# Projection of v moved to the relative-score stage of a decoder block, by 128-token tiles of a stored normalised x, with one small denominator per group

## The edit

v is no longer projected in `phase_project`. The normalised x of each group goes to a new scratch tensor in HBM. `phase_relate` reads it back by tiles of 128 tokens without regard to sequences (25 tiles), transposes, splits and projects them, between the 20 units of relative scores. The split Wv and the bias stay in SBUF for that. The relative scores have one set of four PSUM banks in place of two. In `phase_project` the denominator becomes one accumulation of 16 rows x 400 for each group, with one reciprocal; a matmul with a 0/1 matrix then spreads it to 128 rows for each of the four head groups. The projections of q and k have two PSUM banks in place of three, the numerator two in place of one.

```diff
@@ phase_project, sync
+                def store_xn(g):
+                    sp.wait_ge(xn_ok, GB * (g + 1))
+                    sp.dma_start(xn_d[rows(g)].rearrange("b t d -> t b d"), xn[:]).then_inc(st_xn, DMA)
...
+                    if not (isinstance(g, int) and g + 1 >= NG):
+                        store_xn(g + 1)
                     sp.wait_ge(mo_ok, HG * (g + 1))
                     sp.dma_start(mem_d[rows(g)].rearrange("b p f -> p b f"),
                                  mo.rearrange("p b g t -> p b (g t)")).then_inc(st_m, DMA)
-                    sp.wait_ge(v_ok, GB * (g + 1))
-                    sp.dma_start(v_d[rows(g)].rearrange("b t d -> t b d"), v_sb[:]).then_inc(st_v, DMA)
@@ phase_project, vector
+                def over_den(g):
+                    dve.wait_ge(dadd_ok, g + 1)
+                    nc.vector.reciprocal(rden, rden).then_inc(drec_ok, 1)
+                    dve.wait_ge(drec_ok, 3 * g + 1)
+                    if not first(g):
+                        dve.wait_ge(bc_ok, g * HG)
+                    nc.vector.tensor_copy(rden_hi[:], rden).then_inc(drec_ok, 1)
+                    dve.wait_ge(drec_ok, 3 * g + 2)
+                    nc.vector.tensor_tensor(rden_lo[:], rden, f32(rden_hi[:]), ALU.subtract).then_inc(drec_ok, 1)
...
-                    nc.vector.reciprocal(den[:, o % 2, :], den[:, o % 2, :]).then_inc(drec_ok, 1)
@@ phase_project, tensor
-                def value(g, par, b):
...
-                    for c in range(DC):
-                        last = mm3(nc, p_mm[0:T, n % 3, :], (xnt_hi[par][:, c, toks], xnt_lo[par][:, c, toks]),
-                                   (w_hi[:, 2, c, :], w_lo[:, 2, c, :]), c == 0, c == DC - 1)
+                def denominator(g):
+                    pe.wait_ge(sglo_ok, (g + 1) * HG)
...
+                    for o in range(HG):
+                        last = mm3(nc, p_den[0:NH, 0:GT], (z_hi[:, o, :], z_lo[:, o, :]), (sg_hi[:, o, :], sg_lo[:, o, :]),
+                                   o == 0, o == HG - 1)
+                    last.then_inc(den_ok, 1)
+                def over_den(g, o):
+                    pe.wait_ge(drec_ok, 3 * (g + 1))
                     if o or not first(g):
+                        pe.wait_ge(bcev_ok, g * HG + o)
+                    nc.tensor.matmul(p_bc[:, 0:GT], spread[:, o, :], rden_lo[:], start=True, stop=False)
+                    nc.tensor.matmul(p_bc[:, 0:GT], spread[:, o, :], rden_hi[:], start=False, stop=True).then_inc(bc_ok, 1)
@@ phase_relate, sync
+                def load_xn(t):
+                    if t < NV:
+                        if t >= 2:
+                            sp.wait_ge(t_ok, t - 1)
+                        sp.dma_start(xn[t % 2][:], xn_f[t * P:(t + 1) * P]).then_inc(ld_xn[t % 2], DMA)
...
+                for t in range(2):
+                    load_xn(t)
+                for t in range(NV):
+                    for e in units(t):
+                        if e % (QS // QB) == QS // QB - 1:
+                            store_rel(e // (QS // QB))
+                    sp.wait_ge(v_ok, t + 1)
+                    sp.dma_start(v_f[t * P:(t + 1) * P], v_sb[t % 2][:]).then_inc(st_v[t % 2], DMA)
+                    load_xn(t + 2)
@@ phase_relate, vector
+                for t in range(NV):
+                    for e in units(t):
+                        read_out(dve, nc.vector.tensor_copy, 1, rv_ok, e)
+                    if t + 1 < NV:
+                        norm_lo(t + 1)
+                    dve.wait_ge(vm_ok, t + 1)
+                    if t >= 2:
+                        dve.wait_ge(st_v[t % 2], DMA * (t // 2))
+                    nc.vector.tensor_tensor(v_sb[t % 2][:], p_v[t % 2][:], bv_row[:], ALU.add).then_inc(v_ok, 1)
@@ phase_relate, tensor
+                def value(t):
+                    pe.wait_ge(lo_ok, t + 1)
+                    if t >= 2:
+                        pe.wait_ge(v_ok, t - 1)
+                    for c in range(DC):
+                        last = mm3(nc, p_v[t % 2][:], (xnt_hi[t % 2][:, c, :], xnt_lo[t % 2][:, c, :]),
+                                   (wv_hi[:, c, :], wv_lo[:, c, :]), c == 0, c == DC - 1)
+                    last.then_inc(vm_ok, 1)
...
+                norm_t(0)
+                for t in range(NV):
+                    for e in units(t):
+                        relate(e)
+                    if t + 1 < NV:
+                        norm_t(t + 1)
+                    value(t)
```

More of the change, by code:

```diff
@@ L492, in phase_project @@
         w_raw = sb("p1_w_raw", [P, 2, DC, D])
-        w_hi = sb("p1_w_hi", [P, 3, DC, D], F32R)
-        w_lo = sb("p1_w_lo", [P, 3, DC, D], F32R)
+        w_hi = [sb(f"p1_w_hi{n}", [P, DC, D], F32R) for n in range(2)] + [wv_hi]
+        w_lo = [sb(f"p1_w_lo{n}", [P, DC, D], F32R) for n in range(2)] + [wv_lo]
         bqk = sb("p1_bqk", [P, 2, HG])
-        bv_row = sb("p1_bv_row", [P, D])
-        zm_hi, zm_lo = sb("p1_zm_hi", [P, 2, HG, P], F32R), sb("p1_zm_lo", [P, 2, HG, P], F32R)
+        z_hi, z_lo = sb("p1_z_hi", [P, HG, NH], F32R), sb("p1_z_lo", [P, HG, NH], F32R)
+        m_hi, m_lo = sb("p1_m_hi", [P, HG, P], F32R), sb("p1_m_lo", [P, HG, P], F32R)
+        z_sp, spread = sb("p1_z_sp", [P, HG * NH]), sb("p1_spread", [NH, HG, P], F32R)
         z_col = sb("p1_z_col", [P, HG])
@@ L510, in phase_project @@
         zm = k_sb[:].rearrange("p b g t -> p (b g t)")[:, 0:2 * HG * P].rearrange("p (n g c) -> p n g c", n=2, g=HG)
-        z_bd, m_bd = zm[:, 0], zm[:, 1]
+        m_bd, spread_raw = zm[:, 0], zm[0:NH, 1]
         sg_hi, sg_lo = sb("p1_sg_hi", [P, HG, GT], F32R), sb("p1_sg_lo", [P, HG, GT], F32R)
         mo = arena[:, 0:HG * GT].rearrange("p (b g t) -> p b g t", b=GB, g=HG)
-        sg = [arena[:, (HG + n) * GT:(HG + n + 1) * GT] for n in (0, 1)] + [sb("p1_sg2", [P, GT])[:]]
+        sg = [arena[:, (HG + n) * GT:(HG + n + 1) * GT] for n in (0, 1)] + [w_raw[:, 1, 0, 0:GT]]
@@ L620, in scale @@
                     pool.wait_ge(mv_ok, g + 1)
-                    nc.gpsimd.tensor_tensor(rstd[:], mv[:, :, 1], eps[0:T, :], ALU.add).then_inc(rs_add, 1)
-                    pool.wait_ge(rs_add, g + 1)
+                    nc.gpsimd.tensor_tensor(rstd[:], mv[:, :, 1], eps[0:T, :], ALU.add).then_inc(rs_ok, 1)
+                    pool.wait_ge(rs_ok, 2 * g + 1)
                     nc.gpsimd.tensor_tensor(rstd[:], rstd[:], npow[0:T, :], ALU.pow).then_inc(rs_ok, 1)
@@ L664, in sigma_hi @@
                     nc.scalar.activation(sg_hi[:, o, :], sg[o % 3], ACT.Copy).then_inc(sghi_ok, 1)
-                def denominator(g, o):
-                    act.wait_ge(den_ok, g * HG + o + 1)
+                def denominator(g):
+                    act.wait_ge(den_ok, g + 1)
+                    if first(g):
+                        act.wait_ge(s_wlo, 2)
+                    else:
+                        act.wait_ge(drec_ok, 3 * g)
+                    nc.scalar.activation(rden, p_den[0:NH, 0:GT], ACT.Identity,
+                                         bias=den_eps[0:NH, :]).then_inc(dadd_ok, 1)
+                def over_den(g, o):
+                    act.wait_ge(bc_ok, g * HG + o + 1)
                     if o >= 2 or not first(g):
                         act.wait_ge(mo_ok, g * HG + o - 1)
-                    nc.scalar.activation(den[:, o % 2, :], p_den[:, 0:GT], ACT.Identity,
-                                         bias=den_eps[:]).then_inc(dadd_ok, 1)
+                    nc.scalar.activation(den[:, o % 2, :], p_bc[:, 0:GT], ACT.Copy).then_inc(bcev_ok, 1)
                 def group(g, par, more):
@@ L682, in group @@
                     head(g, HG)
-                    denominator(g, 0)
+                    denominator(g)
                     head(g, HG + 1)
[L685 to L688, removed]
                     if more:
                         norm_hi(g + 1, 1 - par, range(2))
-                    denominator(g, 3)
+                    head(g, HG + 2)
+                    over_den(g, 0)
                     if more:
                         norm_hi(g + 1, 1 - par, range(2, DC))
+                    over_den(g, 1)
+                    head(g, HG + 3)
+                    over_den(g, 2)
+                    over_den(g, 3)
                 split(0)
@@ L702, in _ @@
                 act.wait_ge(s_zbd, HP)
+                nc.scalar.activation(z_hi[:].rearrange("p g n -> p (g n)"), z_sp[:], ACT.Copy)
+                act.wait_ge(s_id, 4)
+                nc.scalar.activation(spread[:], spread_raw, ACT.Copy)
                 act.wait_ge(ld_m, HP * DMA)
-                nc.scalar.activation(zm_hi[:], zm, ACT.Copy).then_inc(zmhi_ok, 1)
+                nc.scalar.activation(m_hi[:], m_bd, ACT.Copy).then_inc(s_whi, 1)
                 groups(act, group)
@@ L760, in memory @@
                     nc.vector.scalar_tensor_tensor(
-                        out=mo[:, :, o, :], in0=p_num[:, 0:GT].rearrange("p (b t) -> p b t", b=GB),
+                        out=mo[:, :, o, :], in0=p_num[:, o % 2, 0:GT].rearrange("p (b t) -> p b t", b=GB),
```

(196 more changed lines are left out.)

79 lines of the change are left out of this document (47 added, 32 removed).

## The program it belongs to

```python
q, k, v = proj(Wq, bq), proj(Wk, bk), proj(Wv, bv)        # of layernorm(x)
scores = einsum('bhqd,bhkd->bhqk', q, k)
scores = scores + einsum('bhqd,qkd->bhqk', q, rel_pos)    # the relative scores
attn = softmax(scores / sqrt(HEAD_DIM))
local_ctx = einsum('bhqk,bhkd->bhqd', attn, v)
sigma_q = elu(q) + 1.0
num = einsum('bhqk,hkv->bhqv', sigma_q, M)
den = einsum('bhqk,hk->bhq', sigma_q, z) + 1e-06
combined = gate * local_ctx + (1.0 - gate) * num / den[..., None]
```

## Baseline

| what | value |
|---|---|
| time, median of 3 | 1605.36 us (1605.35 to 1609.52) |
| the profiled execution | 1607.65 us, its span 1605.8 us |
| mean granted TensorE clock | 0.961 |
| TensorE busy (matmuls) | 1489.3 us, 93% |
| VectorE, ScalarE busy | 856.3 us, 727.4 us |
| 14 to 300 us: TensorE busy, clock, DMA share | 280.12 us of 286, 0.99, 0.42 |
| 300 to 356 us: TensorE busy, clock, DMA share | 49.18 us of 56, 0.52, 0.89 |
| 356 to 372 us: TensorE busy, clock, DMA share | 0, 0.50, 0.73 |

### Profiler output for the unedited kernel

One profiled execution on the slowest core, in us unless ns is written; L12 is line 12 of the kernel. 1 busy time (PEld: TensorE's weight loads), 2 busy tenths in 40 slices (PEclk: granted clock), 3 DMA queues, 4 the chain that ended last, 5 costly groups with the idle time before them and its releaser, 6 DMA issues. The chain is left out here.

```text
span 1605.8 us, 26760 instructions
## 1 busy us (share of the span) xinstructions
PE 1489.3 (93%) x9211; PEld 1126.8 (70%) x9211; DVE 856.3 (53%) x1496; ACT 727.4 (45%) x1981; POOL 225.0 (14%) x304
## 2 busy tenths in 40 slices
PE   5999999882899999999999988899999999999998
PEld 5988999771555555555555554788888788888887
DVE  6877787543455444444444445565455454544444
ACT  4333334233677776666766764442232322223232
POOL 1000000001322223322222224310000000000000
PEclk9999999755999999999999999999999999999999
DMA  5453444496888888888888786412020100202010
GB/s 171 126 161 123 143 143 138 158 392 178 263 260 259 253 250 245 256 265 265 264 250 250 249 279 202 143 59 72 1 79 1 54 27 0 79 1 66 1 40 13
DMA packets 180020, 248.19 MB, mean 155 GB/s; under 512 B 76578, under 2 KB 105378, under 8 KB 179950
## 3 DMA queue, kind: packets, MB, share of 16 engines
q1 hardware_dynamic: 179950, 247.24, 48.3%
HBM read 180.86 MB, written 59.80 MB: 150 GB/s over the span
## 5 line engine op out<-in xcount | busy, mean ns | idle before, releaser
L1204 ACT ACTIVATE p_sc<-p_sc,p_nmax 100x100 f32<-100x100 f32 x512 | 185.6, 366 | 65.2 <-DVE p_nmax L1289 65.2
L1641 ACT ACTIVATE p_h_hi<-p_ph,p_b_col 128x512 fp32r<-128x512 f32 (+2 forms) x112 | 72.0, 643 | 296.0 <-PE p_ph L61 295.9
L1704 DVE SCALAR_TENSOR_TENSOR arena<-p_po,p_gts,arena 128x512 f32<-128x512 f32 x180 | 134.9, 750 | 113.1 <-PE p_po L61 112.4
L1463 PE MATMUL p_px<-p_cn,p_gt 128*100 128x512 f32 (+1 forms) x384 | 180.3, 607 | 0.1
L59 PE MATMUL p_ph<-p_xnt_hi,p_w_lo 128*128 128x512 f32 (+2 forms) x448 | 168.4, 376 | 7.4 <-PEq L1086 4.2
L1439 PE MATMUL p_pup<-p_ct,p_xnt 128*100 128x360 f32 (+1 forms) x512 | 164.8, 475 | 9.1 <-ACT p_xnt L1232 7.5
L60 PE MATMUL p_ph<-p_xnt_lo,p_w_hi 128*128 128x512 f32 (+2 forms) x448 | 165.8, 370 | 0.0
L61 PE MATMUL p_ph<-p_xnt_hi,p_w_hi 128*128 128x512 f32 (+2 forms) x448 | 165.8, 370 | 0.0
L1678 DVE TENSOR_TENSOR p_h_lo<-arena,p_h_hi 128x512 fp32r<-128x512 f32 (+2 forms) x112 | 71.5, 639 | 163.8 <-ACT arena L1644 163.5
L59 PE MATMUL p_po<-p_w_hi,p_h_lo 128*128 128x512 f32 x400 | 156.9, 392 | 2.1 <-DVE p_h_lo L1678 2.1
L60 PE MATMUL p_po<-p_w_lo,p_h_hi 128*128 128x512 f32 x400 | 156.0, 390 | 0.0
(11 more groups left out here) (200 smaller groups left out, 2990.1 us busy)
## 6 DMA issues: line engine op xcount, KB each, us to landing
p_ct<-in_ctx_t SPq DMA_DIRECT2D x32, 1444.0 KB, 7.9
p_cn<-in_ctx_n SPq DMA_DIRECT2D x32, 1280.0 KB
rel_scratch<-p_rs SPq DMA_DIRECT2D x10, 2000.0 KB, 11.0
p_rel<-rel_scratch SPq DMA_DIRECT2D x128, 156.2 KB
p_w_raw<-in_w SPq DMA_DIRECT2D x32, 256.0 KB, 3.1
p_xt<-in_x SPq DMA_DIRECT2D x8, 800.0 KB
q_scratch<-p_q SPq DMA_DIRECT2D x8, 800.0 KB, 3.7
p_q_all<-p_q SPq DMA_DIRECT2D x32, 200.0 KB, 3.9
```

The lines of the kernel that those rows point to most:

```text
L1204: last = nc.scalar.activation(sc[:, h, :], sc[:, h, :], ACT.Exp, bias=nmax[:, h:h + 1], scale=SCALE, accum_out=sums[:, h:h + 1])
L1463: last = nc.tensor.matmul(p_x2[0:T, :], gt[0:r, c, :], cn[par][0:r, c, :], start=c == 0, stop=c == CC - 1)
L1641: nc.scalar.activation(h_hi[:, slot(e, j), 0:n], p_h[j][:, 0:n], ACT.Gelu, bias=bias)
L1704: nc.vector.scalar_tensor_tensor(out=dst, in0=p_o[u % 3][:], scalar=gts[g.par][:, t, e:e + 1], in1=acc[:, t, :], op0=ALU.mult, op1=ALU.add ...
```

## On the chip

Change in run time: +7.4%.

The kernel takes 1729.04 us (median; before 1605.36 us). The ratio is 1.0744, with a 95% interval from 1.0723 to 1.0766: 7.4% slower. One of the five executions of the changed kernel took 3090.43 us, for a reason that nothing here shows; the median counts it, and the ratio leaves it out as slow.

A forecast was written before the change was run, and what follows sets the result against it. TensorE was taken to bound the projection stage (60 us gained) and a closed loop per tile to pace the relative-score stage (175 us lost): about 115 us slower, 1718 us, range 1665 to 1760.

The forecast's parts named there:

- The projection stage is bound by TensorE: Projection stage: TensorE works almost without a gap until 299 us; taking 384 value matmuls away saves about 88 us.
- The new denominator: Projection stage: 64 spread matmuls add 12 us, waits for sigma perhaps 2 us in each of 8 groups; net gain 60 us.
- Each tile is a closed loop: Relative-score stage: bias, store and load issue, landing, transposes and matmuls follow in turn, 9.5 us a round, 23 rounds 219 us.
- The waits let the clock fall in many rounds: Relative-score stage: gaps of 2 to 3 us drop the clock, so twelve matmuls are taken at 4.2 us.
- The stage grows by 175 us: Relative-score stage: 246 us for 71 us, from 219 us of rounds and some 27 us of start, queued transfers and last store.
- The sum: Whole kernel: 175 us lost and 60 us gained, about 115 us slower, 1718 us; slower by over 0.3% given 0.93.
- The way to the other side: Relative-score stage: loads and bias hide behind scores, full clock; stage some 120 us, kernel 1594 us; faster by over 0.3% given 0.05.

## Afterwards

### Why the prediction was right: one closed loop in the score stage

The main cause of the 7.4% is the closed loop around the reload of x in the relative-score stage: load, transposes, projection, bias, store of v, and only then the next load. With the load of tile t+2 issued one tile earlier, ahead of the wait for v and ahead of the store of scores, and nothing else changed, the kernel took 1647.96 us in place of 1729.04 us, and a round 5.9 us in place of 8.9 us on average. That is 81 us of the 124 us by the medians (71 us of 111 us in the spans of the profiled executions). Most of the rest is the small denominator, which alone costs 40 us.

Point by point, with what was forecast first:

- *The projection stage is bound by TensorE; 384 value matmuls of 0.23 us go, 88 us.* Measured: with v projected there again and only the small denominator kept, a group takes 39.15 us, and with the full change 28.14 us; that is 11.0 us a group, 88 us in eight. The stage as a whole gives 85 us, as the first group has a longer wait.
- *The new denominator adds 12 us of spread matmuls and 16 us of waits, so the stage gains 60 us.* This term was mis-sized: the stage gained 45.9 us. The waits were 13.5 us, where the kernel before had 2.4 us. The spread matmuls cost 24 us and not 12, as they and the two matmuls behind each pair start 0.28 us apart, not 0.18. In the first group TensorE also waited 6.8 us for a ScalarE that was still busy with the setup; the kernel before had 1.1 us there. 88 - 11 - 24 - 6 = 47 us is near the measured gain. The kernel with the small denominator alone took 1646.19 us, 40 us more than before, so this part is a cost by itself, although it takes 24 reciprocals of 2.65 us, 64 us, off VectorE: TensorE had hardly a gap in that stage, so they weren't on the path.
- *Each tile is a closed loop of about 9.5 us, 23 of them.* Measured: 8.9 us on average (the first bias add starts at 266.54 us and the 24th at 472.18 us). The landing took 2.7 to 2.9 us in fifteen of the rounds, where 3.1 us was taken, and 3.4 to 5.1 us in the other eight. Seven rounds took 7.3 to 7.4 us and sixteen 8.6 to 10.9 us. So the 9.5 us stands for a mean of two kinds of round, and it was 0.6 us too high.
- *The waits let the clock fall in many rounds.* Measured: a mean granted clock of 0.88 with scores and 0.72 in the tiles without; a row of twelve matmuls takes 2.8 us at full clock and 4.4 us when it begins at 1.2 GHz. It had fallen in all sixteen long rounds. Unneeded matmuls in the wait raised the clock to 0.98 and brought 16 us by the medians, 5 us by the spans of the profiled executions, where the early load brought 81 and 71 us. So the fallen clock adds to the loop and isn't what closes it. At the low level the matmuls of 512 columns start 0.43 us apart, at the high one 0.23 us. The Trainium skill, "TensorE: Matmul & The Clock Gate", section "Wait — 56ns, not 53.3ns?", has 426.7 ns and 215.7 ns for these two; by it the trace agrees in the first and is 14 ns slower in the second.
- *The stage grows by 175 us.* Measured: 153.8 us, from the shorter rounds above and a shorter start and end (18 us beside the 23 rounds, where 27 us was taken for them and for transfers behind the stores of scores).
- *The sum: 115 us slower, 1718 us.* (1605 and 115 are 1720; the forecast has 2 us less.) That it came within 11 us of the 1729.04 us is in part luck. The two errors, 14 us too much gain and 21 us too much loss, partly cancel: 107.9 us in the two stages, 111.1 us in the spans of the profiled executions, 123.7 us in the medians. The last number is larger because the profiled execution of the changed kernel was its fastest, 10 us under the median, while that of the kernel before was 2 us over it; what made the others longer isn't known, since only one was profiled.
- *The way to the other side: loads hidden, full clock, 4.5 us a tile, 1594 us.* The kernel with the early load is that case, and it took 1647.96 us. The estimate had the scores at 1.2 us with full clock. They take 2.5 to 2.6 us at full clock, so a tile costs 5.9 us and the stage 156.0 us, 36 us more than the 120 us taken; the 14 us that the first stage gained less come on top.

Why is the kernel still 42 us behind once the loop is gone? Two sums from the runs say it. The small denominator costs 40 us alone. And v's projection has only changed its place: 85 to 88 us leave the first stage, and 156.0 - 70.1 = 86 us come back in the second. There TensorE had no room for it: it was busy for 49.18 of 56 us in the score stage before, and free for only about 16 us at its end, while the last scores drained.

What stays open is the share of the queue in the long rounds with scores. With the clock kept full by the unneeded matmuls, the loads behind the 2 MB stores took 4.9 to 5.6 us in place of 2.7 to 5.1 us, so clock and queue can't be added up from these runs. In the last tiles, without scores and their stores, the clock alone made the difference: 9.96 us a round against 7.56 us at full clock.

### What to carry to other kernels

A buffer that is free early helps only if the queue's program asks for the next load early: look at what stands ahead of each load in program order, and add up the round from one load to the next before moving work under a stage. If no engine is full in a stretch, read one round of its timeline and write down the chain; here a fallen clock was its echo and went when the wait went. And before work is moved to fill a stage, look at whether the engine that would do it is free there, since a stage that looks bound by DMA can have a busy TensorE as well.

### What the runs showed of the hardware

- Forty score matmuls (32 rows, 100 columns, four row groups) took 2.34 us at the half clock in the kernel before, where they ran alone for 42 us and the granted clock stayed at 0.50, and 2.5 to 2.6 us at full clock between the tiles. In these two stretches their pace doesn't follow the clock.
- Between projections at full clock they didn't let it fall: with the early load the mean clock was 0.99 over 116 us of scores and projections in turn.
- Matmuls with a stationary operand of 16 rows (16x400 moving) and the first two 128-row matmuls behind a pair of them start about 0.28 us after their forerunner; 128-row ones of 400 columns start 0.18 us apart. A stationary operand with 128 rows and 16 columns (the denominator) keeps 0.18 us.
- A load of 256 KB landed 2.7 to 3.0 us after its issue in the last tiles, with no 2 MB store ahead of it, and 3.5 to 5.6 us after it when it was issued 4.6 us behind such a store.
